# First and last stages of an attention block done inside the rows of its middle stage

**Trace summary.** How to read it: one execution, slowest core, us unless ns; L and a number is a source line. 1 busy time by engine, 2 the same in 40 slices (tenths; PEclk the granted TensorE clock), 3 DMA queues, 4 the chain that set the end, 5 groups by cost and what they waited for, 6 DMA issues and landing times.

```text
span 3179.3 us, 31565 instructions
## 1 busy us (share of the span) xinstructions
PE 2200.6 (69%) x8193; PEld 1101.0 (35%) x8193; DVE 2679.6 (84%) x2222; ACT 2996.1 (94%) x2326; POOL 108.2 (3%) x137
## 2 busy tenths in 40 slices
PE   5467766677677666767676676766776667767667
PEld 4333333333333333333333333333333333333335
DVE  6398797979899797979989797989979797998866
ACT  4399999999999999999999999999999999999955
POOL 3100000000000000000000000000000000000035
PEclk8599999989999998999999998999999998999965
DMA  4535344444534343443524434343434343453243
GB/s 128 174 83 141 75 110 100 102 101 98 131 82 127 79 108 96 108 107 87 147 65 122 94 99 112 95 121 84 132 84 104 99 109 95 96 138 71 54 117 98
DMA packets 95399, 331.67 MB, mean 104 GB/s; under 512 B 24059, under 2 KB 25090, under 8 KB 72706
## 3 DMA queue, kind: packets, MB, share of 16 engines
q1 hardware_dynamic: 95362, 331.24, 41.7%
HBM read 223.42 MB, written 107.74 MB: 104 GB/s over the span
## 4 chain that ended last, share of the span: by engine, by line
ACT 49%; issue 25%; PE 13%; DVE 9%; SPq 2%; DMA 1%; ACTq 1%; POOL 0%; DVEq 0%; POOLq 0%
ACT sins L862 36%; ACT acc L869 11%; DVE acc L1080 7%; PE ps L683 6%; PE ps L691 4%; ACT L869 1%; PE ps L623 1%; DMA acc<-in_L_attn_x 1%; PE ps L608 1%; PE ps L766 1%; PE ps L614 1%; ACTq L860 1%; SPq L405 0%; DVE sins L950 0%; ACT acc L832 0%
## 5 line engine op out<-in xcount | busy, mean ns | idle before, releaser
L862 ACT ACTIVATE sins<-ps 128x1536 f32<-128x1536 f32 (+1 forms) x1728 | 2304.1, 1555 | 19.7 <-PE ps L683 19.3
L683 PE MATMUL ps<-qt,kt 128*128 128x512 f32 x5120 | 1663.0, 435 | 609.5 <-ACT sins L862 589.7
L1080 DVE SCALAR_TENSOR_TENSOR acc<-acc,ratio,sins 128x2048 f32<-128x2048 f32 x768 | 1748.2, 2344 | 0.0
L683 PEld LDWEIGHTS ps<-qt,kt 128*128 128x128 f32 x5120 | 843.9, 190 | 1392.1 <-ACT sins L862 1271.6
L1080 DVE SCALAR_TENSOR_TENSOR acc<-sins,ratio 128x2048 f32<-128x2048 f32 x256 | 592.6, 2345 | 240.7 <-ACT sins L862 240.6
L691 PE MATMUL ps<-acc,v_s 128*32 128x512 f32 x2048 | 323.8, 752 | 262.2 <-ACT acc L869 262.2
L869 ACT ACTIVATE acc<-acc,alpha_s 128x2048 f32<-128x2048 f32 x256 | 488.0, 1989 | 0.4
L691 PEld LDWEIGHTS ps<-acc,v_s 128*32 128x32 f32 x2048 | 55.4, 122 | 522.3 <-ACT acc L869 440.8
L1089 DVE COPY o_sb<-ps 128x512 f32<-128x512 f32 x64 | 44.0, 687 | 153.1 <-PE ps L691 153.1
L832 ACT ACTIVATE acc<-ps 128x512 f32<-128x512 f32 x48 | 28.7, 597 | 96.5 <-PE ps L608 96.4
L800 POOL TENSOR_TENSOR acc<-acc,gb_bc 128x512 f32<-128x512 f32 x16 | 20.2, 1262 | 2915.0 <-DMA acc<-x_scratch 2914.8
(11 more groups left out here) (92 smaller groups left out, 566.7 us busy)
## 6 DMA issues: line engine op xcount, KB each, us to landing
qt<-q_image SPq DMA_DIRECT2D x512, 320.0 KB, 5.8
q_image<-q_hi SPq DMA_DIRECT2D x64, 640.0 KB
kt<-k_image SPq DMA_DIRECT2D x256, 128.0 KB, 6.8
k_image<-k_sp SPq DMA_DIRECT2D x192, 128.0 KB
q_image<-q_lo SPq DMA_DIRECT2D x32, 640.0 KB
acc<-in_L_attn_x SPq DMA_DIRECT2D x16, 256.0 KB, 3.0
x_scratch<-acc SPq DMA_DIRECT2D x16, 256.0 KB, 3.9
hT_scratch<-acc SPq DMA_DIRECT2D x16, 256.0 KB, 3.5
```

The lines of the kernel that those rows point to most:

```text
L683: mm = nc.tensor.matmul(ps[:, (s % SETS) * BANKS_SET + i, :], kt[:, slot, a, P * kb:P * (kb + 1)], qt[:, slot, f, :], start=True, stop=True)
L862: act.activation(ring[:, at:at + hi - lo, :], ps[:, bank:bank + hi - lo, :], ACT.Sin, scale=-TWO_PI_DOWN).then_inc(b_sin, 1)
L1080: ins = nc.vector.scalar_tensor_tensor(out=acc[:, unit, :], in0=before, scalar=ratio[:, h, f - 1:f], in1=sins[:, m % SINS, :], op0=ALU.mul ...
```

**Starting point.**

| | before |
|---|---|
| time, median of 3 runs | 3178.59 us |
| profiled execution, its own time | 3181.09 us |
| its span | 3179.3 us |
| ScalarE busy | 2996.1 us (94%) |
| VectorE busy | 2679.6 us (84%) |
| TensorE matmul busy | 2200.6 us (69%) |
| GpSimd busy | 108.2 us (3%) |
| granted TensorE clock, mean | 0.9 |

**Reference program.**

```python
def attention(x):                      # x: (16, 512, 128)
    q, k, v = heads(x @ Wq.T + bq), heads(x @ Wk.T + bk), heads(x @ Wv.T + bv)   # (B, 16, 512, 8)
    sim = einsum('bhid,bhjd->bhij', q, k) / sqrt(8) / (abs(temperature) + 0.1)
    scores = sum(alpha[:, f] * sin(2*pi * sim / FREQS[f] + phi[:, f]) for f in range(5))
    w = sigmoid(scores)
    w = w / (w.sum(-1) + 1e-10)
    out = merge(einsum('bhij,bhjd->bhid', w, v)) @ Wo.T + bo
    return normalised(out) * gamma + beta
def ffn(x):
    return tanh(x @ weight @ aux_weight1 @ aux_weight2 + bias)
x = x + 0.5 * ffn(layernorm(x))
x = x + attention(layernorm(x))
x = x + 0.5 * ffn(layernorm(x))
```

**Patch.** Nothing is computed otherwise but for the order of some additions and products in the norms: (y - mean) times gamma comes ahead of the factor of the deviation, and beta is added to x1 before it is stored. The first stage shrinks to rows 0 and 1. Row b of the middle stage now also holds the first feed-forward and both norms of row b+2, and the division, projection, norm and second feed-forward of row b-1; a single last row is finished behind the loop. Their tiles have SBUF of their own. TensorE does this work as single matmuls between the angle sets, in the two PSUM banks of projections and values; ScalarE does one Tanh for each of the two feed-forwards, ahead of the sigmoids of a half; the other normalisations and all copies out of PSUM are VectorE's, and GpSimd has the powers and the addition of beta. The split of keys and queries moves to the end of the second half. hT is no longer stored in DRAM, but copied from one SBUF tile to the other by a DMA. The setup is put in another order: rows 0 and 1 are loaded first. In the diff, first_transposes(r, bank, n), first_feed_forward and their like do for rows 0 and 1 what the functions of the old first stage did; token_product is one 128 by 128 matmul of an open sum, and x_spread makes statistics.

```diff
+                sp.wait_ge(c_out, i + 1)
+                alone(sp, "sync")
+                sp.dma_start(hc_flat, oT_d[bass.ds(i, 1)].rearrange("o d l -> d (o l)")).then_inc(c_lh, 16)
+                sp.wait_ge(c_st, i * 16 + STORE_CREDIT)
+                alone(sp, "sync")
+                sp.dma_start(xc[:, :, :], x1_d[bass.ds(i, 1)].rearrange("o p t d -> p (o t) d")).then_inc(c_lx, 16)
...
+                sp.wait_ge(b_rst, (i + 1) * 16)
+                alone(sp, "sync")
+                sp.dma_start(rc[:, :], rden_d[bass.ds(i, 1)].rearrange("o (h d) l -> (o h) d l", d=1)
+                             .to_broadcast([H, HD, L])).then_inc(c_lr, 16)
...
+            def move_hT(i):
+                sp.wait_ge(b_vps, i * HALVES + HALVES)
+                alone(sp, "sync")
+                sp.dma_start(hT[:, :], hTa[:, :]).then_inc(b_h, 16)
...
+                sp.wait_ge(a_xb, r - FIRST + 1)
+                alone(sp, "sync")
+                sp.dma_start(x1_d[bass.ds(r, 1)].rearrange("o p t d -> p (o t) d"), xa[:, :, :]).then_inc(a_stx, 16)
...
+                sp.wait_ge(a_stx, (r - FIRST) * 16)
+                alone(sp, "sync")
+                sp.dma_start(xa[:, :, :], x[bass.ds(r, 1)].rearrange("o (p t) d -> p (o t) d", t=TC)).then_inc(a_x, 16)
...
+                sp.wait_ge(c_out, i + 2)
+                alone(sp, "sync")
+                sp.dma_start(out[bass.ds(i, 1)].rearrange("o (p t) d -> p (o t) d", t=TC), xc[:, :, :]).then_inc(c_st, 16)
...
+            def row(i, first, further, more, last):
+                if not first:
+                    store_heads(i - 1, NQ - 1)
+                    load_denominators(i - 1)
+                    load_heads(i - 1)
                 next_pair(i, 0)
                 if not first:
-                    store_heads(i - 1, NQ - 1)
+                    store_reciprocals(i - 1)
+                    load_reciprocals(i - 1)
+                if not last:
+                    move_hT(i)
                 next_pair(i, 1)
-                if not last:
-                    sp.wait_ge(b_vps, i * HALVES + HALVES)
+                if not last and not first:
+                    sp.wait_ge(b_ld[1], (i * PAIRS_HALF + HALVES) * PAIR_DMAS * 16)
                     alone(sp, "sync")
-                    sp.dma_start(hT[:, :], hT_d[bass.ds(i + 1, 1)].rearrange("o d l -> d (o l)")).then_inc(b_h, 16)
-                if not first:
-                    load_denominators(i - 1)
+                    write_image(i + 1, 0)
                 next_pair(i, 2)
                 next_pair(i, 3)
-                if not last:
-                    write_image(i + 1, 0)
+                if further:
+                    store_x1(i + FIRST)
                 store_heads(i, 0)
-                if not first:
-                    store_reciprocals(i - 1)
+                store_heads(i, 1)
+                if more:
+                    load_x(i + FIRST + 1)
+                if first:
+                    write_image(1, 0)
                 next_pair(i, 4)
-                store_heads(i, 1)
                 next_pair(i, 5)
...
-            pipelined(pe, ((2, feed_forward(A_FF, a_c1, a_ff)),
-                           (1, transposes(xn, A_TR, a_n1, a_t1)),
-                           (1, spread_tables),
-                           (4, transposes(hn, A_TR, a_n2, a_t2, a_c2)),
...
+            first_transposes(0, 2, 1)
+            spread_tables()
+            first_transposes(1, 4, 1)
+            first_feed_forward(0, 3)
+            first_feed_forward(1, 0)
+            first_transposes(0, 2, 2)
+            first_transposes(1, 4, 2)
+            pe.wait_ge(f_c[0], 2)
+            pe.wait_ge(s_tables, 1)
+            for part in range(2):
+                project(BK_B, 1, part, hT, b_kps)
+            for part in range(2):
+                project(BK_A, 0, part, hT, b_qps)
+            for t in range(TC):
+                values(V_FIRST, 0, t)
...
+            def beside_first_half(b, s, first, further):
...
+                            project(BK_A, 0, part, hTa, b_qps)
+                if further:
+                    if X_T_FROM <= s < X_T_FROM + TC:
+                        if s == X_T_FROM:
+                            pe.wait_ge(a_n1, b + 1)
+                            pe.wait_ge(b_xk, b + 1)
+                            if not first:
+                                pe.wait_ge(b_o, b * NQ - 1 + COPY_CREDIT)
+                        mm = transpose(BK_B, wa, s - X_T_FROM)
+                        if s == X_T_FROM + TC - 1:
+                            mm.then_inc(a_t1, 1)
+                    if X_FF_FROM <= s < X_FF_FROM + TC:
+                        if s == X_FF_FROM:
+                            pe.wait_ge(a_c1, b + 1)
+                            fill_bias(BK_B, 1)
+                        mm = token_product(BK_B, wa, wf[:, :], s - X_FF_FROM)
+                        if s == X_FF_FROM + TC - 1:
+                            mm.then_inc(a_ff, 1)
+                if V1_FROM <= s < V1_FROM + TC:
+                    if s == V1_FROM:
+                        if first:
+                            pe.wait_ge(b_xq, 2)
+                        else:
+                            pe.wait_ge(b_o, b * NQ + COPY_CREDIT)
+                            pe.wait_ge(b_h, b * 16)
+                    values(BK_A, 1, s - V1_FROM)
+                if not first and OUT_FROM <= s < OUT_FROM + TC:
+                    if s == OUT_FROM:
+                        pe.wait_ge(c_on, b)
+                        pe.wait_ge(b_v, b * HALVES + 2)
+                    heads_product(s)
...
+            def beside_second_half(b, s, first, further, last):
+                if further and X1_T_FROM <= s < X1_T_FROM + TC:
+                    if s == X1_T_FROM:
+                        pe.wait_ge(a_n2, b + 1)
+                        pe.wait_ge(b_o, b * NQ + 1 + COPY_CREDIT)
+                    mm = transpose(BK_B, wa, s - X1_T_FROM)
+                    if s == X1_T_FROM + TC - 1:
+                        mm.then_inc(a_t2, 1)
+                if not first and X2_T_FROM <= s < X2_T_FROM + TC:
+                    if s == X2_T_FROM:
+                        pe.wait_ge(c_n, b)
+                        if further:
+                            pe.wait_ge(a_c2, b + 1)
+                        else:
+                            pe.wait_ge(b_o, b * NQ + 1 + COPY_CREDIT)
+                    x2_transposed(s)
+                if not last and V0_FROM <= s < V0_FROM + TC:
+                    if s == V0_FROM:
+                        pe.wait_ge(b_o, b * NQ + 2 + COPY_CREDIT)
+                        pe.wait_ge(b_h, (b + 1) * 16)
+                    values(BK_A, 0, s - V0_FROM)
+                if not first and X2_FF_FROM <= s < X2_FF_FROM + TC:
+                    if s == X2_FF_FROM:
+                        pe.wait_ge(c_c, b)
+                    x2_feed_forward(s)
+                if further:
+                    for part in range(2):
+                        if s == KEYS_FROM + part:
+                            if part == 0:
+                                pe.wait_ge(b_v, b * HALVES + 3)
+                            project(BK_A, 1, part, hTa, b_kps)
+                        if s == QUERIES_FROM + part:
+                            if part == 0:
+                                pe.wait_ge(b_xk, b + FIRST + 1)
+                            project(BK_A, 0, part, hTa, b_qps)
...
+                            beside_first_half(b, s, first, further)
+                        else:
+                            beside_second_half(b, s, first, further, last)
                     if not end:
                         for s in range(SETS):
                             angle_set(nb, nh, s)
-                    if half == 0 and not last:
...
                     for t in range(TC):
                         pe.wait_ge(b_sig, b * UNITS_ROW + half * UNITS + G + t)
                         attend(b, QPH * half, t)
-                    if half == 0 and not last:
-                        pe.wait_ge(b_xq, b + 2)
-                    elif not end:
-                        pe.wait_ge(b_v, n_half + 2)
+                    if half == 0:
+                        pe.wait_ge(b_v, b * HALVES + 2)
+                        if not first:
+                            pe.wait_ge(c_z, b)
+                    elif further:
+                        pe.wait_ge(b_xq, b + FIRST + 1)
+                    elif not last:
+                        pe.wait_ge(b_v, b * HALVES + 3)
+                    else:
+                        pe.wait_ge(b_o, b * NQ + 2 + COPY_CREDIT)
                     pe.wait_ge(b_sig, b * UNITS_ROW + (half + 1) * UNITS)
-                    for t in range(TC if end else EARLY):
+                    for t in range(TC):
                         attend(b, QPH * half + 1, t)
             pe.sem_inc(b_pv, PV_CREDIT)
-            pe.wait_ge(a_th, B)
-            pe.wait_ge(a_c2, B)
+            pe.wait_ge(f_c[1], 2)
+            pe.wait_ge(f_th[1], 1)
             pe.wait_ge(b_v, 1)
```

(249 more changed lines are left out.)

697 lines of the change are left out of this document (291 added, 406 removed).

**Estimate beforehand.** ScalarE was taken to set the pace in the middle stage. From 3178.6 us, 73 saved in front and 89 behind, with 43 paid in the rows (2.7 a row), gave 3060 us, range 3025 to 3110.

**After the run.** Run time went up by 0.99%.

The changed kernel takes 3209.12 us (median of four runs, 3208.19 to 3212.0): 1.0099 times the time before, 95% interval 1.0082 to 1.0117. It is 1% slower, where 3060 us was forecast. The ratio goes with four runs of the kernel before, whose median is 3177.97 us.

A forecast was written before the change was run, and what follows sets the result against it.

The forecast's parts named there:

- What the ends give back: Ahead of and behind the rows: first sine near 78 us, 73 saved; last row's tail 45 us, 89 saved.
- Tanh without further table loads: ScalarE in the rows: two Tanh of 0.59 us, no further table loads, 1.2 us a row.
- About 1 us a row for angle sets that come late: ScalarE in the rows: about 1 us a row lost to angle sets late behind the extra matmuls.
- 0.5 us a row of ScalarE's time lost to VectorE: In the rows: VectorE's added work nearly fills its gaps, costing ScalarE 0.5 us a row.
- The work behind this term: VectorE in the rows: about 18 us more a row for statistics, moments, three normalisations and copies.
- The way to the other side: Rows: VectorE's bursts outgrow gaps and six ring slots, each row 12 us longer, about 3209 us; slower given 0.04.

**Why the prediction was wrong.**

The change was forecast to make the kernel faster, at 3060 us; it took 3209. **The main cause of the slow result is that TensorE, in program order, waits inside the rows for copies that VectorE does too late, and the angle sets wait with it.** With five of those copies, and VectorE's division by the row sums, done two to three sines earlier, and the same work on every engine, the kernel took 3107 us, 102 us less, and ScalarE's waits for angle sets fell from 154.4 to 24.6 us. The second cause is a pair of table loads: with each Tanh put behind a sigmoid it took 3163 us, 46 us less. With both edits it took 3063 us, 3.7% faster than before the change.

- **What the ends give back: right in kind, 10 us too small.** The prediction took 151.7 us ahead of the first sine and 134 us behind the last sigmoid and put 78 and 45 in their place. Measured: 76.1 and 37.5, so 172 us saved, where 162 were forecast. That 78 came so close is partly luck: the first projection was put near 38 us and came at 31.5, and the way from it to the first sine was put at 40 us and took 44.6.
- **Tanh without further table loads: wrong.** The forecast was 1.2 us a row for two Tanh of 0.59 us. That came from the outer stages of before, where 32 Tanh had no load of their own. The order in the rows is sine, Tanh, sigmoid, and there the trace has 29 further loads of 1.283 us, 37 us in all. The Trainium skill, "ScalarE: Activation LUTs", section "Table sets: the hidden batching unit", lists tanh both in the set that sigmoid anchors and in the one of exp. For sigmoid and Tanh the trace agrees: with the Tanh put behind a sigmoid, it has no load. Behind a sine, Tanh has a load and the sigmoid after it one more; which set each load brought, no row shows. The order of the functions decided the number of loads.
- **About 1 us a row for angle sets that come late: wrong, and the largest miss.** Measured, ScalarE waited 154.4 us for angle sets instead of 19.3; in one middle row it was 12.6 us instead of 1.1. The prediction put the lateness down to the extra matmuls and didn't ask what each of them waits for. TensorE works two sets ahead of ScalarE, and VectorE some sines behind it. A copy that is written one sine ahead of its use in VectorE's program therefore comes too late by the distance of the two: VectorE's copy of the transposed x1, at the ninth sine of the second half, ended at 1554.8 us, TensorE wanted it at 1550.5. With that single copy two sines earlier the kernel took 3154.3 us, 55 us less. The wait was also followed by 4.8 us at a granted clock of 0.50, in which an angle set took TensorE 1.64 us instead of 0.97; the prediction had no term for it. The Trainium skill, "PSUM — Partial Sum Buffer", section "Engine vs sequencer instructions", says that matmuls start and complete in program order. The trace agrees: through the wait of 4.45 us not one angle matmul ran, though ScalarE had emptied both of their sets of banks by 1552.1, and the next ones followed the transpose at 1554.91 within 0.1 us, without a wait of their own.
- **0.5 us a row of ScalarE's time lost to VectorE: hidden here, and low where it shows.** The waits of ScalarE for a free slot of the ring of sines were 1.0 us in all here and 22.4 (1.4 a row) once the late copies were out of the way. The work behind this term, put at 18 us a row, came to 14.3: VectorE was busy for 171.6 us of one row after and for 157.3 us before.
- **The way to the other side: its number came true, its mechanism didn't.** The prediction's rival said that VectorE's bursts outgrow the gaps and the ring, each row gets 12 us longer, and the time is 3209 us. Rows did get about 13 us longer. But 38.7 us of VectorE work added to the gap between the halves changed the time by 3 us, and VectorE idled for 6.2 us there without it. It was not the amount of VectorE's work there but the place of its copies; that the number was met is luck.

The stretch from the first sine to the last sigmoid grew by 203 us. In the traces that is 135 us of further waits for angle sets, 37 of table loads, 17 of Tanh and 10 of longer sines, about 200 in all. That the sines' busy time grew by 10 us is read from the rows; why, no run was made to show.

**What to carry to other kernels.**

When side work is threaded through a loop paced by one engine, list for every instruction of the in-order engine what it waits for, and place the producer by the distance between the engines' positions in the trace, not by the loop index that both programs use. A wait in front of a small matmul costs all that stands behind it: ScalarE stood for 4.6 us here because of a transpose of 0.45 us. Group the functions of ScalarE so that one that shares a table with its successor comes behind the function that fixes the table.

**What was not expected of the hardware.**

TensorE's granted clock was low behind a wait as short as 1.11 us: it was 1.00 ahead of the wait and through it (1575.00 to 1590.68 us) and 0.52 in the 3.32 us behind it.

A switch of the table on ScalarE cost no more than the load itself here: the last sine ended at 1514.15 us, the load started at 1514.16 and Tanh at 1515.46, 1.31 us in all. The Trainium skill ("ScalarE: Activation LUTs", "What ACT_TABLE_LOAD costs") gives 1283 ns for the load, which agrees, and a further 1380 ns for a drain; in this timeline no such time shows, and the measurement decides.
